# One count of sums per batch, edge features loaded by four blocks, and a small GpSimd clear between gathers in a graph network kernel

### What is the reference?

```python
def _segment_sum(src, seg, n):
    return jax.ops.segment_sum(src, seg, n)

# layer 0: h = bn(x @ w1.T + b1);  agg = segment_sum(h[src], dst);  conv = agg @ wr.T + br + h @ wroot.T
#          out = bn(gelu(conv) @ w2.T + b2) + x
# layer 1: support = x @ W;  out = segment_sum(support[dst] * edge_weight[:, None], src) + b
# layer 2: three times   h = x @ W;  segment_sum(h[src] * norm[:, None], dst) + b   (gelu between them)
# layer 3: msg = relu(x[src] + edge_attr);  h = x + x + segment_sum(msg, dst)
#          f = gelu(bn(h) @ W1.T + b1) @ W2.T + b2;  bn(h + f)
x = _layernorm(x + layer(x))   # after each of the four
```

### What was edited?

Four edits. (1) TensorE raises `summed` once for a batch of four pairs and not for each pair; all who wait for it count in batches, and the tables of ends and needs are made in batches. (2) Where the edges are sorted (as here), the edge features of a batch come with one DMA of 512 rows and not with four of 128; the other branch, which isn't taken here, gets semaphores of its own. (3) In stages 0, 2, 3 and 4 each gather but those of the first batch is followed by a clear of a 128 x 8 tile on GpSimd, and by a wait for that clear (`link`). (4) The loads of x raise two semaphores for 25 tiles each and not four for 13 each.

```diff
--- before.py
+++ after.py
@@ -19,7 +19,7 @@
 ONEHOTS = 8
 EAS = 8
 BEHIND = 4
-XG = 13
+XG = 25
 BANKS = 4
 WORDS = 8
 REC_U = 4
@@ -43,7 +43,8 @@
     GB = -(-B // BATCH)
     TT = T + 1
     PAD = T * P
-    assert DH == 2 and HALF <= 512 and PAD > N and SLOTS >= T + 3 + 2 * BATCH
+    assert E // P > (GB - 1) * BATCH
+    assert BATCH == 4 and DH == 2 and HALF <= 512 and PAD > N and SLOTS >= T + 3 + 2 * BATCH
 
 
     assert WORDS == 2 * BATCH and SLOTS * W < 1 << 16 and B < 1 << 16 and SLOTS & (SLOTS - 1) == BANKS & (BANKS - 1) == 0
@@ -101,6 +102,7 @@
         bn_s = sb("bn_s", [P, 5, DH])
         unsorted = sb("unsorted", [1, 1], I32)
         dcol = sb("dcol", [P, 1])
+        spacer = sb("spacer", [P, 8])
         cols = {"dst": sb("cols_dst", [P, 6])}
         cols_i = sb("cols_i", [P, 2], I32)
 
@@ -192,6 +194,10 @@
             each = sum(size(kk) for kk in range(g, GB, GROUPS))
             return sm(f"gathered{g}"), 16 * (n * each + sum(size(kk) for kk in range(g, k + 1, GROUPS)))
 
+        def ea_loads(k):
+
+            return 1 if k < GB - 1 or E % P == 0 else 2
+
         def before_stage(n):
 
             return n - (n > 1)
@@ -227,8 +233,8 @@
             def free_slots(n, k):
 
                 if 0 <= k < GB - GROUPS:
-                    last_pair = sp.value_load(need[AGGS[n][0]][0:1, k:k + 1], min_val=1, max_val=PAIRS + 1)
-                    sp.wait_ge(sm(f"summed{n}"), last_pair)
+                    last_batch = sp.value_load(need[AGGS[n][0]][0:1, k:k + 1], min_val=1, max_val=QB + 1)
+                    sp.wait_ge(sm(f"summed{n}"), last_batch)
                     sp.sem_inc(sm("freed"), 1)
 
             def relay(n):
@@ -273,7 +279,7 @@
             for i, name in enumerate(("b1", "g1", "beta1", "br", "b2", "g2", "beta2")):
                 columns(i, "L0_gnn_" + name)
             relay(0)
-            sp.wait_ge(sm("summed0"), PAIRS + 1)
+            sp.wait_ge(sm("summed0"), QB + 1)
             sp.wait_ge(sm("xr_free"), 1)
             for q, name in enumerate(("L0_gnn_w1", "L0_gnn_wr", "L0_gnn_wroot", "L0_gnn_w2")):
                 load(wnat[:, q, :, :], a[name].rearrange("(h o) k -> o h k", o=P), sm("wnat_in"))
@@ -327,9 +333,13 @@
                 for k in range(GB):
                     if k >= 2:
                         sp.wait_ge(sm("landed5"), (k - 1) * BATCH)
-                    for b in range(k * BATCH, min(B, (k + 1) * BATCH)):
-                        n = min(P, E - b * P)
-                        sp.dma_start(EA[0:n, b % EAS, :], a["edge_attr_256"][b * P:b * P + n, :])\
+                    at, full = k * BATCH, min(BATCH, E // P - k * BATCH)
+                    sp.dma_start(EA[:, at % EAS:at % EAS + full, :],
+                                 a["edge_attr_256"][at * P:(at + full) * P, :].rearrange("(b p) d -> p b d", p=P))\
+                      .then_inc(sm(f"ea_in{k % 2}"), 16)
+                    if (at + full) * P < E and k == GB - 1:
+                        n = E - (at + full) * P
+                        sp.dma_start(EA[0:n, (at + full) % EAS, :], a["edge_attr_256"][E - n:E, :])\
                           .then_inc(sm(f"ea_in{k % 2}"), 16)
             with sp.Else():
                 with nc.allow_non_contiguous_dma(reason="a word of each record"):
@@ -340,6 +350,9 @@
                           .then_inc(sm("eid_in"), 16)
                 sp.wait_ge(sm("eid_in"), 16 * -(-B // step))
                 sp.sem_inc(sm("eid_ready"), 1)
+                for k in range(GB):
+                    sp.wait_ge(sm(f"ea_gathered{k % 2}"), 16 * sum(min(BATCH, B - kk * BATCH) for kk in range(k % 2, k + 1, 2)))
+                    sp.sem_inc(sm(f"ea_in{k % 2}"), 16 * ea_loads(k))
 
             for t in range(T):
                 n = min(P, N - t * P)
@@ -414,13 +427,13 @@
             def gather(n, features=False):
                 which, name = AGGS[n]
                 if n > 2:
-                    pool.wait_ge(sm(f"summed{n - 1}"), PAIRS + 1)
+                    pool.wait_ge(sm(f"summed{n - 1}"), QB + 1)
                 for k in range(GB):
                     if k >= GROUPS:
                         if n < 5:
                             pool.wait_ge(sm("freed"), before_stage(n) * (GB - GROUPS) + k - GROUPS + 1)
                         else:
-                            pool.wait_ge(sm(f"summed{n}"), (k + 1) * BATCH - SLOTS + T)
+                            pool.wait_ge(sm(f"summed{n}"), -(-((k + 1) * BATCH - SLOTS + T - 1) // BATCH) + 1)
                     here = range(k * BATCH, min(B, (k + 1) * BATCH))
                     if features:
                         if k >= 2:
@@ -428,12 +441,14 @@
                         for b in here:
                             pool.indirect_dma_start(
                                 out=EA[:, b % EAS, :], out_offset=None, in_=a["edge_attr_256"][:, :],
-                                in_offset=bass.IndirectOffsetOnAxis(ap=eid[:, b:b + 1], axis=0)).then_inc(sm(f"ea_in{k % 2}"), 16)
+                                in_offset=bass.IndirectOffsetOnAxis(ap=eid[:, b:b + 1], axis=0)).then_inc(sm(f"ea_gathered{k % 2}"), 16)
                     for b in here:
                         pool.indirect_dma_start(
                             out=ring_v[:, b % SLOTS, 0:D], out_offset=None, in_=table[name][:, :],
                             in_offset=bass.IndirectOffsetOnAxis(ap=idx_ap[which][:, b:b + 1], axis=0))\
                             .then_inc(landing(n, k)[0], 16)
+                        if k > 0 and n < 5:
+                            link(gp.memset(spacer[:, :], 0.0))
 
             pool.wait_ge(sm("disorder_known"), 1)
             disorder = pool.value_load(unsorted[0:1, 0:1], min_val=0, max_val=E)
@@ -468,7 +483,7 @@
                 gather(5, features=True)
 
 
-            pool.wait_ge(sm("summed5"), PAIRS + 1)
+            pool.wait_ge(sm("summed5"), QB + 1)
             for t in range(T):
                 pool.wait_ge(sm("evicted5"), t + 1)
                 if t >= 8:
@@ -572,8 +587,9 @@
                                                   skip_runtime_bounds_check_because="a block's number modulo the ring")
                         to = nc.s_assert_within(words[BATCH + j], 0, (BANKS - 1) * 512,
                                                 skip_runtime_bounds_check_because="a tile's number modulo the banks")
-                        pe.matmul(acc4[:, ds(to, width)], onehot[:, (q * BATCH + j) % ONEHOTS, :], ring[:, ds(slot, width)],
-                                  start=False, stop=True, skip_group_check=True).then_inc(sm(f"summed{n}"), 1)
+                        last = pe.matmul(acc4[:, ds(to, width)], onehot[:, (q * BATCH + j) % ONEHOTS, :], ring[:, ds(slot, width)],
+                                         start=False, stop=True, skip_group_check=True)
+                    last.then_inc(sm(f"summed{n}"), 1)
 
             pe.wait_ge(sm("constants"), 1)
             pe.wait_ge(sm("turnable"), 1)
@@ -816,7 +832,7 @@
                 if into is H and n < 5:
                     act.wait_ge(*written(name))
                 for t in range(T):
-                    end = act.value_load(tile_end[which][0:1, t:t + 1], min_val=1, max_val=PAIRS + 1)
+                    end = act.value_load(tile_end[which][0:1, t:t + 1], min_val=1, max_val=QB + 1)
                     act.wait_ge(sm(f"cleared{n}"), t + 1)
                     act.wait_ge(sm(f"summed{n}"), end)
                     from_ = bank[t % BANKS]
@@ -985,7 +1001,8 @@
                 c = cols[which]
                 dve.wait_ge(sm("pairs_mm"), k + 1)
                 link(copy(c[0:TT, 0:2], bank[7][0:TT, 0:2]))
-                ts(tile_end[which][:, :], bank[7][0:1, 2:2 + TT], 1.0, None, ALU.add)
+                link(ts(tile_end[which][:, :], bank[7][0:1, 2:2 + TT], float(2 * BATCH - 1), None, ALU.add))
+                ts(tile_end[which][:, :], tile_end[which][:, :], 2, None, ALU.logical_shift_right)
                 link(tt(c[0:TT, 2:3], c[0:TT, 4:5], c[0:TT, 0:1], ALU.subtract))
 
             def mark_pairs(k, which):
@@ -1012,9 +1029,10 @@
             def pairs_needed(which):
 
                 s = scr[which]
+                first_blocks = s["b"].rearrange("p (q j) -> p q j", j=BATCH)[:, :, 0]
                 link(ts(need_cols[:, 2:4], kcol[:, 0:2], float(BATCH), float(BATCH - 1), ALU.mult, ALU.add))
                 for i in range(2):
-                    link(ts(s["oh"], s["b"], need_cols[:, 2 + i:3 + i], 0.0, ALU.is_le, ALU.add,
+                    link(ts(s["oh"][:, 0:QB], first_blocks, need_cols[:, 2 + i:3 + i], 0.0, ALU.is_le, ALU.add,
                             accum_out=need_cols[:, i:i + 1]))
                 dve.sem_inc(sm("need_counted"), 1)
 
@@ -1055,9 +1073,9 @@
                     lasts[which][0:1, 2 * q:2 * q + 2], engines=[ET.DVE], min_val=0, max_val=1023,
                     skip_runtime_bounds_check_because="made of clamped numbers")
                 if q >= 2:
-                    dve.wait_ge(sm(f"summed{n}"), (q - 1) * BATCH + 1)
```

(7 more changed lines are left out.)

### What does the profiler show before the change?

One profiled execution on the slowest core, in us unless ns is written; L12 is line 12 of the kernel. 1 busy time (PEld: TensorE's weight loads), 2 busy tenths in 40 slices (PEclk: granted clock), 3 DMA queues, 4 the chain that ended last, 5 costly groups with the idle time before them and its releaser, 6 DMA issues.

```text
span 7520.6 us, 62662 instructions
## 1 busy us (share of the span) xinstructions
PE 4617.2 (61%) x16417; PEld 3361.0 (45%) x16417; DVE 2566.4 (34%) x5722; ACT 765.8 (10%) x1874; POOL 5193.3 (69%) x4854
## 2 busy tenths in 40 slices
PE   4555669866666665155556655656555556555557
PEld 2434459644454544144344444445444444343346
DVE  6532122744444443621111211113111115444445
ACT  0000012222222221000000100002000001000002
POOL 5777750188888888277776677775777774777774
PEclk9877889988888887577777877778777777777768
DMA  2333334166666666633333333333333334666661
GB/s 75 95 103 104 105 114 140 18 72 72 71 71 72 72 71 72 208 105 105 105 105 101 109 105 105 105 105 111 105 105 105 105 104 135 195 194 194 194 196 55
DMA packets 505767, 823.64 MB, mean 110 GB/s; under 512 B 97648, under 2 KB 374168, under 8 KB 505432
## 3 DMA queue, kind: packets, MB, share of 16 engines
q0 software_dynamic: 307488, 621.85, 36.8%
q1 hardware_dynamic: 197944, 197.76, 8.2%
HBM read 652.40 MB, written 166.83 MB: 109 GB/s over the span
## 4 chain that ended last, share of the span: by engine, by line
POOL 60%; issue 22%; PE 9%; DVE 5%; DMA 3%; SPq 0%; ACT 0%; DVEq 0%; POOLq 0%; ACTq 0%
POOL ring L433 47%; POOL sums_by_src L455 13%; PE acc L494 3%; PE acc L499 2%; DMA ring<-table_x,idx_dst 2%; PE acc L575 1%; DVE X L1095 1%; DVE H L963 1%; DMA sums_by_src<-ring,E 1%; PE bank L494 1%; DVE ring L1076 1%; PE bank L499 1%; PE bank L485 1%; PE acc L485 0%; DVE stats L1092 0%
## 5 line engine op out<-in xcount | busy, mean ns | idle before, releaser
L575 PE MATMUL acc<-ring,onehot 128*128 x8320 | 2931.0, 514 | 2233.1 <-DVE onehot L1066 2218.0
L575 PEld LDWEIGHTS acc<-ring,onehot 128*128 128x128 f32 x8320 | 2031.5, 255 | 3131.0 <-issue 2765.2
L433 POOL DMA_INDIRECT ring<-table_g,idx_dst x2346 | 2230.2, 951 | 961.8 <-issue 713.7
L1066 DVE TENSOR_TENSOR onehot<-iota_row,dl_dst 128x512 f32<-128x512 f32 x1040 | 719.0, 692 | 3163.7 <-SPq L237 3017.2
L455 POOL DMA_INDIRECT sums_by_src<-ring,E x832 | 1285.4, 1545 | 652.6 <-ACT ring L892 399.4
L433 POOL DMA_INDIRECT ring<-table_x,idx_dst x782 | 820.1, 1049 | 329.3 <-issue 318.6
L433 POOL DMA_INDIRECT ring<-in_x_dram,idx_dst x782 | 781.8, 1000 | 285.7 <-issue 253.5
L503 PE MATMUL bank<-H,ring 128*128 x1664 | 567.5, 500 | 501.3 <-ACT ring L883 501.3
L503 PEld LDWEIGHTS bank<-H,ring 128*128 128x128 f32 x1664 | 386.1, 243 | 603.3 <-issue 539.0
L1281 DVE TENSOR_SCALAR ring<-acc,E 128x128 f32<-128x128 f32 x832 | 283.9, 403 | 757.1 <-PE acc L503 757.1
L823 ACT COPY H<-acc 128x256 f32<-128x256 f32 x196 | 73.0, 373 | 3909.1 <-PE acc L575 3909.1
(11 more groups left out here) (247 smaller groups left out, 2631.8 us busy)
## 6 DMA issues: line engine op xcount, KB each, us to landing
E<-in_edge_attr_dram SPq DMA_DIRECT2D x781, 128.0 KB, 3.0
ring<-table_g,idx_dst POOLq DMA_INDIRECT x2346, 2.7
sums_by_src<-ring SPq DMA_DIRECT2D x4, 6272.0 KB, 40.4
ring<-sums_by_src SPq DMA_DIRECT2D x48, 512.0 KB, 5.3
table_g<-H SPq DMA_DIRECT2D x147, 128.0 KB, 1.7
sums_by_src<-ring,E POOLq DMA_INDIRECT x832, 3.8
ring<-in_x_dram,idx_dst POOLq DMA_INDIRECT x782, 2.8
ring<-table_x,idx_dst POOLq DMA_INDIRECT x782, 3.5
```

The lines of the kernel that those rows point to most:

```text
L433: pool.indirect_dma_start(out=ring_v[:, b % SLOTS, 0:D], out_offset=None, in_=table[name][:, :], in_offset=bass.IndirectOffsetOnAxis(ap=id ...
L575: pe.matmul(acc4[:, ds(to, width)], onehot[:, (q * BATCH + j) % ONEHOTS, :], ring[:, ds(slot, width)], start=False, stop=True, skip_group_ ...
L1066: last = tt(onehot[:, s:s + BATCH, :], iota_row[:, :].unsqueeze(1).to_broadcast((P, BATCH, P)), dl_ap[which][:, q * BATCH:(q + 1) * BATCH] ...
```

### How long did it take before?

| | |
|---|---|
| time, median of 3 runs | 7517.35 us (7516.12 to 7519.66) |
| the profiled execution, its own time | 7522.4 us |
| its span in the trace | 7520.6 us |
| granted TensorE clock, mean | 0.795 |
| busy: GpSimd / TensorE matmul / VectorE / ScalarE | 5193.3 / 4617.2 / 2566.4 / 765.8 us |
| chain that ended last: GpSimd / issue / TensorE / VectorE / DMA | 60% / 22% / 9% / 5% / 3% |
| gathers at L433, of tables g / x / input x | 2346 / 782 / 782 |
| scatters at L455 | 832 |

### What was predicted before the run?

GpSimd's gathers were taken to pace five of the six sums. From 7517 us, less 125 for the clears, plus 6 for x, with 0 for the other edits, came about 7398; predicted 7400 us, range 7140 to 8370.

### What happened to the run time?

Run time went up by 4.8%.

The changed kernel takes 7876.15 us (median; 7873.18 to 7881.91) against 7518.98 us for the kernel before, timed beside it. The ratio is 1.0475, with a 95% interval of 1.0464 to 1.0487: slower by 357 us. The profiled execution has a span of 7876.5 us, at a mean granted clock of 0.768.

A forecast was written before the change was run, and what follows sets the result against it.

The forecast's parts named there:

- a saving and its opposite case: Clears behind gathers of four stages: 125 us saved, about 7398 us; or 809 us added, about 8330 us; slower given 0.41.
- That GpSimd's gathers pace the kernel, and that the clears decide: Five of six sums: gathers every 1.25 us on GpSimd set the time, and 3,112 clears, all on the chain, decide.
- The count per batch: TensorE's raising of `summed`: claimed to act in slack, with later evictions and fewer increments, for about 0 us.
- the 22% of the chain without a visible cause: Chain of waits: 22% was given to unexplained pauses such as the 0.30 us between GpSimd's gathers, beside 47% to gathers.
- VectorE's 3017 us of waiting: First table_g stage: VectorE was said to wait 3017 us for landed gathers, as a sign that TensorE is not the bound.
- the 0.30 us pause between two gathers is not added to a clear's cost: Between GpSimd's gathers: the pause belongs to a gather directly behind a gather, so the clear replaces it; the likelier case.
- the strongest case against the forecast: Clears on GpSimd: 0.30 us belongs to every gather; clear and link add 0.26 us each, 809 us; slower given 0.41.
- the pause behind the clear, taken as 0.16 us: Between clear and next gather on GpSimd: 0.16 us idle, so 1.21 us a gather in place of 1.25.
- -125 us: Four stages with clears: the saving forecast from 3,112 gathers at 0.04 us each.
- Edge features by four blocks, taken as 0, give or take 20 us: Edge-feature loads: claimed off the chain, since VectorE waits there for gathered rows (542 us) and not for features.
- x by two semaphores, 6 us: Loads of x: waiting for 25 tiles in place of 13 starts the turning some 6 us later.

### Why was the prediction wrong?

The main cause is the wait that stands between each clear and the next gather. With the linked clears added alone to the kernel before, the time rose from 7533.3 to 7852.2 us (+319). With the same clears, but each wait moved behind the next gather, it was 7559.3 us (+26). So 293 of the 319 us come from where the wait stands. The trace gives them in two ways, 295 us together: GpSimd's gathers follow each other every 1.34 us in place of 1.26 (3,112 x 0.08 = 249 us), and about 52 times it stands idle for 1.16 us in place of 0.27 (52 x 0.89 = 46 us). All of it falls on the chain that ends last. The measured 7876 us lies inside the stated range of 7140 to 8370 us, but that range was drawn around a saving and its opposite case, and the time is near neither.

- **That GpSimd's gathers pace the kernel, and that the clears decide: right.** Taking the clears out of the changed kernel brought it from 7876 us, in its own comparison, to 1.0047 times the kernel before. The count per batch took nothing from the four stages: they last as long as before (980 us each for stages 2 to 4), where TensorE, busy 61% of the whole, has slack. That the slack absorbs the later counts is argued and not shown. Two readings behind this step were too wide: the 22% of the chain without a visible cause are not all pauses between gathers (3,910 x 0.30 us are 1173 us, 16% of the span), and VectorE's 3017 us of waiting are of all stages and not of one.
- **That the 0.30 us pause between two gathers is not added to a clear's cost: right, and the strongest case against the forecast, the clear and its wait on top of an unchanged pause and 8330 us, fell with it.** A clear starts directly behind its gather, and where nothing waits for it the next gather starts 0.12 + 0.18 = 0.30 us after the last one ended. The clear hides in the pause nearly whole.
- **The step that failed: the pause behind the clear, taken as 0.16 us, and so a period of 0.95 + 0.10 + 0.16 = 1.21 us, a saving of 0.04 us a gather.** Measured was 0.95 + 0.12 + 0.27 = 1.34 us, a loss of 0.09 us. The 0.16 us was the pause of one ordinary GpSimd instruction behind another. In front of a gather, 0.18 us pass even without a wait on the clear, and 0.27 us with it. So no form of the clear that was measured saves anything; the best keeps the old pause. That turned -125 us into +280 us, and the sign of the whole with it.
- **Not foreseen: the long pauses.** A pause of 1.16 us about every 56 gathers adds some 46 us. The kernel before had none, and neither had the kernel with the wait moved. What fills these pauses wasn't measured. The regular count of 56 gathers and clears points to the instruction stream and not to data, but that is only argued. The number of instructions fetched isn't enough for it: the two instruction queues moved 364 packets with the linked clears and 359 with the wait moved, where there was no such pause.
- **Edge features by four blocks, taken as 0, give or take 20 us: undersized.** With the clears out, going back to single blocks won 23 us and cut stage 5, the last run of gathers, from 1082 to 1064 us. In the full change, stage 5 was 38 us longer than before; 12 of these are missing in the kernel that lacks only the clears of the earlier stages, and why is open. In both kernels with the larger loads the gathers of stage 5 got longer, and GpSimd's idle time did not. I had asked only whether VectorE waits for the features, which it still doesn't. What the loads act on is the moment at which the additions run.
- **Which gathers get longer.** What counts is when a gather starts. One that starts while VectorE adds edge features takes 0.92 us and what is left of the addition (188 of 195 such gathers in the kernel before, 192 of 193 in the changed one, to within 0.06 us); one that starts earlier takes 0.947 us, as if alone, though the addition runs beside it. About one gather in four starts in an addition, before and after. But what was left of the addition rose from 0.31 to 0.50 us on the mean of these, and all the stretching in additions grew from 54 to 91 us. (Some 190 gathers start while VectorE makes one-hot matrices and take 1.08 us, in both kernels alike.) Between the kernels with single and with merged loads, both without the clears, it grew from 60 to 79 us, which is the 19 us of that stage. The additions do start later: 2.81 us after the last gather of their four ended, on the mean, in the changed kernel and 2.60 in the one before, and 2.70 against 2.60 in the pair without the clears. By the profile they wait for the gathered rows there. Why these are later beside the larger loads stays open; an addition itself takes as long (1224 and 1222 ns).
- **What holds such a gather.** The Trainium skill, page "SBUF — State Buffer", section "SBUF: two separate sides", says that of the port pair that VectorE and GpSimd share the one that starts first has it for its whole instruction while the other is blocked, and that VectorE takes it in a 2-port mode or, against a GpSimd operation that reads SBUF, for an operation with two inputs in SBUF. The addition has two inputs in SBUF and the gather takes its row numbers from there, and the trace agrees where the gather is second. It doesn't where the addition is second: 170 of 196 additions of the changed kernel start while a gather runs, and take 1.22 to 1.25 us like the others. So that this port is the cause is argued.
- **x by two semaphores, 6 us: right.** The first turning of x starts 16.8 us after the first weight load in place of 11.1, 5.7 us later. What is left with the count per batch and the x loads alone is 10 us (ratio 1.0013), 6 of which this would explain. The stretch from the last gather of stage 0 to the first of stage 2, in which x is loaded, takes 2066 to 2069 us in the three kernels with this edit and 2059 to 2061 us in the three without; the count per batch changes with it and isn't separated.

The parts add up: 319 us for the linked clears, 23 us for the edge features and 10 us for the rest are 352 us of the 357. The interval of the 10 us alone reaches from 2 to 17 us, so that the sum comes so near is in part luck.

### What carries over to other kernels?

Before adding an instruction to the engine that sets the pace, ask separately what the instruction costs and what the wait for it costs. Here the clear fitted into a pause that was there anyway, and the wait for it did not. An engine off the chain can also stretch the instructions on it by the moment at which it runs; a check of who waits for whom doesn't show that. If a wait for one's own engine is needed only to order two writes of the same tile, put it in front of the second write and not behind the first. And a pause measured between two kinds of instruction isn't the price in front of a third: take it from a row with the same pair, or count the forecast as open.

### What did the runs show of the hardware?

- Two indirect gathers on GpSimd lie 0.30 us apart, and a clear of 128 x 8 put between them leaves 0.30 us in all (0.12 + 0.18). A wait for that clear's semaphore ahead of the next gather adds 0.09 us. The Trainium skill, page "Perfetto Trace Analysis", section "Per-instruction lifecycle: what the profiler-reported window actually captures", says that on every engine the wait for a semaphore and its propagation fall outside the profile's bars. This agrees: the 0.09 us lies between two bars of unchanged length (0.12 and 0.95 us). Whether the semaphore's way or the wait instruction itself fills it, no run here separates.
- With that wait in place a pause of 1.16 us came about every 56 gathers, and with the wait one gather later there was none, at the same 7,966 GpSimd instructions in the profile.
- In stage 5, merging four loads of 128 KB into one of 512 KB on SyncE's queue made GpSimd's gathers beside them longer (1057 to 1081 ns on the mean), though neither engine waits for the other.
- A gather that starts while VectorE adds two SBUF tiles of 128 x 1024 ends 0.92 us after the addition does, so it took up to 2.1 us; the few that start within 0.02 us of the addition's start are not stretched. A gather already running when the addition starts takes 0.947 us, and neither it nor the addition is slowed.
